# One branch with two program variants, a rotation behind an accumulator copy, and four projections moved by a chunk

**Profiler page.** How to read it: one execution, slowest core, us unless ns; L and a number is a source line. 1 busy time by engine, 2 the same in 40 slices (tenths; PEclk the granted TensorE clock), 3 DMA queues, 4 the chain that set the end, 5 groups by cost and what they waited for, 6 DMA issues and landing times.

```text
span 430.1 us, 7386 instructions
## 1 busy us (share of the span) xinstructions
PE 381.2 (89%) x2820; PEld 149.6 (35%) x2820; DVE 274.1 (64%) x574; ACT 332.7 (77%) x422; POOL 138.7 (32%) x195
## 2 busy tenths in 40 slices
PE   4778869799997999898979989999999899999994
PEld 4445314124321142212112221211223466565663
DVE  4869895998430419998104499996422766666665
ACT  1277866796797979999979999999998556666660
POOL 5640375065045040303020040200202354646452
PEclk9889988699998999999999999999999999999999
DMA  6600002000380000116300002120000000101011
GB/s 165 172 0 2 3 22 72 11 0 2 71 150 4 27 0 2 50 50 114 84 27 2 27 24 75 49 75 2 24 2 2 24 2 0 51 0 52 0 51 49
DMA packets 28364, 16.53 MB, mean 38 GB/s; under 512 B 18848, under 2 KB 25760, under 8 KB 28320
## 3 DMA queue, kind: packets, MB, share of 16 engines
q1 hardware_dynamic: 27744, 15.73, 14.0%
q10 hardware_dynamic: 576, 0.21, 0.2%
HBM read 6.50 MB, written 2.10 MB: 20 GB/s over the span
## 4 chain that ended last, share of the span: by engine, by line
PE 35%; ACT 28%; DVE 18%; issue 13%; POOL 2%; DMA 1%; POOLq 0%; DVEq 0%; ACTq 0%
ACT probs L602 27%; PE pp L1200 12%; PE pp L1153 7%; PE pp L1216 5%; PE pp L1132 4%; PE pp L1086 3%; DVE yden L807 2%; PE pp L1005 2%; POOL probs L500 2%; DVE rb L350 1%; DVE ra L355 1%; DVE ra L360 1%; DMA x<-in_L_attn_x_dram 1%; DVE ra L717 1%; DVE nvb L642 1%
## 5 line engine op out<-in xcount | busy, mean ns | idle before, releaser
L602 ACT ACTIVATE probs<-pp 128x1024 f32<-128x1024 f32 x272 | 252.3, 1134 | 24.1 <-PE pp L1132 23.8
L1153 PE MATMUL pp<-probs,vst 128*32 128x512 f32 (+3 forms) x1280 | 150.9, 555 | 8.9 <-POOL probs L500 5.9
L500 POOL TENSOR_SCALAR_AFFINE_SELECT probs<-probs 128x256 f32<-128x256 f32 (+1 forms) x112 | 55.0, 509 | 231.2 <-ACT probs L602 228.7
L1132 PE MATMUL pp<-stacks 64*128 64x512 f16 (+3 forms) x640 | 99.1, 359 | 19.8 <-issue 5.4
L1132 PEld LDWEIGHTS pp<-stacks 64*128 64x128 f16 x640 | 24.8, 94 | 143.5 <-ACT probs L602 114.8
L528 POOL TENSOR_TENSOR probs<-probs 128x512 f32<-128x512 f32 x28 | 42.7, 1525 | 35.7 <-ACT probs L623 35.6
L1200 PE MATMUL pp<-xh,qkv 128*128 128x512 f16 x128 | 48.5, 379 | 1.4 <-DVE probs L973 1.4
L1200 PE MATMUL pp<-xl,qkv 128*128 128x512 f16 x128 | 48.5, 379 | 0.0
L1153 PEld LDWEIGHTS pp<-probs,vst 128*32 128x32 f32 x1280 | 27.5, 110 | 58.1 <-issue 41.8
L944 DVE COPY yraw<-pp 128x512 f32<-128x512 f32 x16 | 10.9, 689 | 57.0 <-PE pp L1153 57.0
L614 ACT ACTIVATE probs<-pp 128x512 f32<-128x512 f32 x32 | 19.1, 597 | 30.7 <-PE pp L1200 30.5
(11 more groups left out here) (142 smaller groups left out, 361.1 us busy)
## 6 DMA issues: line engine op xcount, KB each, us to landing
x<-in_L_attn_x_dram SPq DMA_DIRECT2D x4, 512.0 KB, 5.5
w<-in_L_ffn_w_gate_up_dram SPq DMA_DIRECT2D x8, 256.0 KB, 2.7
ynum<-yraw SPq DMA_DIRECT2D x16, 128.0 KB, 2.7
yden<-yraw SPq DMA_DIRECT2D x16, 128.0 KB, 3.0
out_dram<-x SPq DMA_DIRECT2D x3, 512.0 KB, 3.2
w<-in_L_ffn_w_proj_dram SPq DMA_DIRECT2D x4, 256.0 KB, 2.7
out_dram<-x SPq DMA_DIRECT2D x4, 128.0 KB, 1.8
wqkv<-in_L_attn_Wq_dram SPq DMA_DIRECT2D x1, 256.0 KB, 6.2
```

What stands on the lines that cost most here:

```text
L500: nc.gpsimd.affine_select(out=d, in_=d, compare_op=ALU.is_ge, fill=0.0, base=0, pattern=[[0, d.shape[1]], [1, BLK]], channel_multiplier=-1 ...
L602: nc.scalar.activation(probs_v[:, n % PRING, 2 * p:2 * p + 2, :], pair(SLOT[("S", n, p)])[:, :, :], ACT.Exp, scale=exp_scale).then_inc(pro ...
L1132: ins = mm(pair(SLOT[u])[:, j, col:col + CH - q0], kst[rows, i, BLK * s:BLK * (s + 1)], qst[rows, c % 2, RATIO // 2 * i + p, q0:CH], start ...
L1153: ins = mm(acc(i)[32 * r:32 * r + 32, q0:CH], vst[:, s, i, :], probs_v[:, n % PRING, bank, col:col + CH - q0], start=s == 0, stop=n == LAS ...
```

**Old kernel.**

- time, median of 3 runs: 432.65 us (430.44 to 433.29)
- the profiled execution: its own time: 431.88 us
- its span: 430.1 us
- TensorE matmul busy: 381.2 us, 89% of the span
- ScalarE busy: 332.7 us, 77%
- VectorE busy: 274.1 us, 64%
- GpSimd busy: 138.7 us, 32%
- exponentials (line 602): 272 of 1134 ns, 252.3 us
- chain that ended last: PE 35%, ACT 28%, DVE 18%, issue 13%

**Computes.**

```python
xn = layernorm(x)
q, k, v = xn @ Wq + bq, xn @ Wk + bk, xn @ Wv + bv      # 16, 4, 4 heads of 16
q_r = rope(q / (norm(q) + 1e-6) * alpha * 4)            # per head
k_r = rope(k / (norm(k) + 1e-6))
attn = softmax(where(causal, q_r @ k_r.T / 4, -inf))
y = (attn @ v) @ Wo + bo
h = silu(xn @ Wg.T) * (xn @ Wu.T)                       # Wg, Wu, Wp ternary per group of 64
out = x + y + rms_norm(h) @ Wp.T
```

**Patch.** TensorE and VectorE branch on `big` once. Each has its part of the program twice, with the row maxima and without, and takes one of the two: TensorE from the first transposes of x on, VectorE from the start of the plan on. The rotation of chunk 1 (rope_b) stands behind the copy of chunk 0's first accumulator. The projections of blocks 12 to 15 stand in chunk 2 at its steps 1, 3, 5 and 9 instead of in chunk 1 at its steps 11, 13, 15 and 17, and GpSimd's copy of their values after the first group of chunk 2.

```diff
-Q_STEP = {11: 12, 13: 13, 15: 14, 17: 15}
+Q_STEP = {1: 12, 3: 13, 5: 14, 9: 15}
...
-        if c == 1 and n - first[c] in Q_STEP:
+        if c == 2 and n - first[c] in Q_STEP:
             plan.append(("Q", Q_STEP[n - first[c]]))
...
-                if kind == "c" and c == 1 and i == RATIO - 1:
+                if kind == "c" and c == 2 and i == 0:
                     values(NCH - 1)
...
             dve.wait_ge(big_ready, 1)
             big = nc.vector.value_load(bigf[0:1, 0:1], min_val=0, max_val=1)
-            for e in plan:
+            def attend(large):
+
+                for e in plan:
...
                 elif e[0] == "R":
                     c = e[1]
-                    with nc.vector.If(big > 0):
+                        if large:
                         row_maxima(c)
...
                     if e[1] == 0:
                         squares(1)
                         rope_a(1)
-                        rope_b(1)
...
                         nc.vector.tensor_copy(yraw[:, i % 2, :], acc(i)).then_inc(acc_out, 1)
-                        if c == 2 and i == 0:
+                            if c in (0, 2) and i == 0:
                             rope_b(c + 1)
...
+            linked = count[0]
+            with nc.vector.If(big > 0):
+                attend(True)
+            done, count[0] = count[0], linked
+            with nc.vector.Else():
+                attend(False)
+            assert count[0] == done
...
             keep_warm(WARM[0])
-            x_turn(0, pp[:, 0, :])
...
             pe.wait_ge(big_ready, 1)
             big = nc.tensor.value_load(bigf[0:1, 0:1], min_val=0, max_val=1)
...
+            def project_and_attend(large):
+
+                x_turn(0, pp[:, 0, :])
...
-                    with nc.tensor.If(big > 0):
+                        if large:
                         if c:
                             n0 = min(n for n, st in enumerate(steps) if st[0] == c)
                             pe.wait_ge(probs_ready, UBASE[n0])
...
+            with nc.tensor.If(big > 0):
+                project_and_attend(True)
+            with nc.tensor.Else():
+                project_and_attend(False)
```

More of the change, by code:

```diff
@@ new lines, in attend @@
+            def attend(large):
+                for e in plan:
+                    if e[0] == "T":
+                        _, c, k = e
+                        if e not in BY_ACT:
+                            dve.wait_ge(turned, NT * c + UNITS.index(k) + 1)
+                            turn_out(nc.vector.tensor_copy, c, k, pairh(SLOT[e])).then_inc(turned_out, 1)
+                        if c and k == UNITS[-1]:
+                            normalise(0, 0)
+                            if c == 1:
+                                normalise(0, 1)
+                                squares(2)
+                                rope_a(2)
+                                rope_b(2)
+                    elif e[0] == "R":
+                        c = e[1]
+                        if large:
+                            row_maxima(c)
+                    elif e[0] == "S":
+                        if e[1] == 0:
+                            squares(1)
+                            rope_a(1)
+                    elif e[0] == "O":
+                        _, c, half = e
+                        dve.wait_ge(xbo_ready, c + 1)
+                        dve.wait_ge(o_psum, 2 * c + half + 1)
+                        b0 = BPC * c + 2 * half
+                        rows = x[:, b0:b0 + 2, :]
+                        nc.vector.tensor_tensor(rows, pair(SLOT[e])[:, 0, :].rearrange("p (n c) -> p n c", c=C), rows,
+                                                ALU.add).then_inc(o_out, 1)
+                        if half:
+                            if c == 1:
+                                squares(c + 2)
+                                rope_a(c + 2)
+                            pieces(c + 1, 0)
+                    elif e[0] == "N":
+                        normalise(e[1], 0)
+                    elif e[0] == "M":
+                        scale_h(pair(SLOT[e])[:, 0, 0:128])
+                    elif e[0] == "W":
+                        u = e[1]
+                        dve.wait_ge(w_turned, u + 1)
+                        src = pair16(SLOT[e])
+                        if u == 0:
+                            ins = nc.vector.tensor_copy(wguT[:, :, 0:F], src.rearrange("p (a h) -> p a h", a=2))
+                        elif u == 1:
+                            ins = nc.vector.tensor_scalar(wguT[:, :, F:2 * F], src.rearrange("p (a h) -> p a h", a=2),
+                                                          hscale[:, 0:1], None, ALU.mult)
+                        else:
+                            ins = nc.vector.tensor_copy(wpT[:, :, :], src.rearrange("p (h c) -> p h c", c=C))
+                        ins.then_inc(w_turned_out, 1)
+                    elif e[0] == "V":
+                        n = e[1]
+                        c, i, kind = steps[n]
+                        if n == LASTV[(c, i)]:
+                            dve.wait_ge(values_done, n + 1)
+                            p = RATIO * c + i
+                            if p >= 2:
+                                dve.wait_ge(y_in[i % 2], 32 * (p // 2))
+                            nc.vector.tensor_copy(yraw[:, i % 2, :], acc(i)).then_inc(acc_out, 1)
+                            if c in (0, 2) and i == 0:
+                                rope_b(c + 1)
+                            if c + 1 < NCH and i == 1:
+                                rope_c(c + 1)
+                            if i == 2 and c == NCH - 1:
+                                normalise(c, 0)
+                            if i == RATIO - 1 and 0 < c < NCH - 1:
+                                normalise(c, 1)
+                            if i < RATIO - 1:
+                                pieces(c, i + 1)
@@ L1088, in out_projection @@
                 ins.then_inc(o_psum, 1)
[L1091 to L1112, removed]
-                    with nc.tensor.If(big > 0):
-                        if c:
-                            n0 = min(n for n, st in enumerate(steps) if st[0] == c)
-                            pe.wait_ge(probs_ready, UBASE[n0])
-                        else:
[L1118 to L1126, removed]
-                        for s, q0, col in parts_of(n):
[L1128 to L1143, removed]
-                    if n in MASKED:
-                        pe.wait_ge(masked, MASKED[n])
-                    else:
-                        pe.wait_ge(probs_ready, UBASE[n + 1])
-                    for s, q0, col in parts_of(n):
-                        for r in range(RATIO):
-                            bank = r
-                            if kind == "c":
-                                bank, col = r % 2, 2 * BLK * (r // 2)
-                            ins = mm(acc(i)[32 * r:32 * r + 32, q0:CH], vst[:, s, i, :],
-                                     probs_v[:, n % PRING, bank, col:col + CH - q0],
-                                     start=s == 0, stop=n == LASTV[(c, i)])
-                    ins.then_inc(values_done, 1)
-                elif kind == "O":
-                    out_projection(e[1], pair(SLOT[e]), (2 * e[2], 2 * e[2] + 1))
-                elif kind == "M":
-                    pe.wait_ge(maxima_ready, 1)
-                    mm(pair(SLOT[e])[:, 0, 0:128], ra[:, 0:128], identf[:, :], start=True, stop=True).then_inc(maxima_psum, 1)
-                elif kind == "W":
-                    u = e[1]
-                    pe.wait_ge(w_quant, NPIECE)
-                    dst = pair16(SLOT[e])
-                    for k in range(16):
-                        if u < 2:
-                            a, r = divmod(k, 8)
-                            col = (8 * u + r) * C + 128 * a
-                        else:
-                            ht, dt = divmod(k, 2)
-                            col = 2 * F // 128 * C + dt * F + 128 * ht
-                        ins = nc.tensor.transpose(dst[:, 128 * k:128 * (k + 1)], wq[:, col:col + 128], identb[:, :])
-                    ins.then_inc(w_turned, 1)
@@ new lines, in project_and_attend @@
+            def project_and_attend(large):
+                x_turn(0, pp[:, 0, :])
+                pe.wait_ge(wqkv_in, 48)
+                for pb in range(FIRST_Q // 2):
+                    for p in TURN_AHEAD[pb]:
+                        if p >= 2:
+                            pe.wait_ge(xh_ready, p - 1)
+                        x_turn(p, pp[:, p % 2, :])
+                    pe.wait_ge(xT_ready, pb + 1)
+                    for b in (2 * pb, 2 * pb + 1):
+                        if b >= 4:
+                            pe.wait_ge(qkv_ready, b - 3)
+                        qkv_block(b, qkv_bank(b))
+                        if b >= 4:
+                            qkv_bias(qkv_bank(b))
+                    if pb == 1:
+                        pe.wait_ge(bias_ready, 1)
+                        for b in range(4):
```

(86 more changed lines are left out.)

**Predicted.** ScalarE's exponentials run nearly back to back, so gaps left by other engines set the time. Gains of 2 + 4.3 + about 0.5 = 6.8 us, from 432.65, give 426.0 us, range 421.5 to 430.5.

**Outcome.** New time over old: 1.0079, so slower.

| | before | after |
|---|---|---|
| median of 13 runs each, us | 432.06 | 435.13 |
| lowest and highest, us | 428.27 to 433.53 | 434.39 to 435.47 |
| ratio, with 95% interval | | 1.0079 (1.0054 to 1.0104) |
| the profiled execution, its span, us | 431.88, 430.1 | 435.13, 433.3 |
| TensorE matmul busy, us | 381.2 | 381.3 |

The changed kernel is 0.8% slower, outside the range of the prediction. No engine has more instructions; the loss is in waits, and in VectorE, whose same 574 instructions take 3.1 us longer. ScalarE does the same 272 exponentials in the same order in both kernels, so the starts of chosen ones, read from the timelines, tell where the time went. The chunks begin with exponentials 1, 21, 73 and 157; numbers 67 and 136 stand 6 and 21 exponentials ahead of the next chunk's first.

The account below looks back on a forecast made before the run.

Parts of the forecast that it names:

- the move of the projections: Chunks 1 and 2: four projections at 1.56 us each on TensorE; chunk 1 wins about what chunk 2 loses, counted 0.
- the way to the other side: Chunk 1 stays held by VectorE, chunk 2 pays 7.6 us for the projections, VectorE's jump takes more than priced: 434 us.
- VectorE's jump: Just before chunk 0's copies, on the path: costs about 2 us, delays chunk 1's transposes too, so 4 becomes 2.
- The copy ahead of the rotation: Chunk 0: ScalarE idles 3.71 us as the accumulator copy follows chunk 1's rotation; at most 4 us can come back.
- The 0.5 us counted for matmuls no longer at the low clock: TensorE: matmuls no longer run at the low clock, a gain of about 0.5 us.
- TensorE's gaps at the starts of chunks 2 and 3: TensorE waits 2.42 and 2.70 us there; with one branch both go, 2.0 + 2.3 = 4.3 us won.
- TensorE's single branch: Before the first transposes: it falls into TensorE's idle time there; no cost was counted.

**Why the prediction was wrong.**

The changed kernel takes 0.8% more time (ratio 1.0079, 1.0054 to 1.0104) where 426.0 us, 1.5% less, were predicted. The main cause is the move of the four projections, which costs about 6 us: with them back in chunk 1 and all else as changed, the kernel took 430.32 us instead of 435.13, and moved alone they made the kernel before 1.8% slower. The second is VectorE's one branch, with which the first exponential started 5.45 us later; alone it made the kernel before 1.1% slower, and moved into idle time in the changed kernel it gave 431.46 us. What the change wins, 8.4 us (3.45 + 2.32 + 2.63), doesn't cover the two.

- **The step that failed: the move of the projections was put at 0, as "chunk 1 wins about what chunk 2 loses". It cost 5.9 us.** That takes TensorE for the limit of chunk 1's middle, where it was 9.78 us busy of 10. But the output projection's bank comes free only after VectorE's addition to x, and VectorE ended the rotation before it at 104.52 us, together with TensorE (104.61), so that nothing was to be won by giving TensorE less. The projections filled that wait and kept TensorE's clock up. Without them TensorE waited 5.81 us, then ran at a granted clock of 0.68 in the next 10 us, and VectorE itself came later: its addition stood 30.9 us after chunk 1's first exponential instead of 29.0, mostly because the rotation's last step took 3.50 us instead of 2.20. Chunk 1 got 2.25 us longer instead of shorter. How much of this each of the three makes is not separated. In chunk 2, where ScalarE runs back to back, the projections cost 3.69 us. The prediction named the way to the other side, at 434 us: chunk 1 held by VectorE, chunk 2 paying 7.6 us, a dearer jump. Its first and last parts were right; chunk 2 paid half of that, and that chunk 1 would lose was not in it.
- **VectorE's jump, priced like TensorE's long jumps at 2 us: mis-sized, it cost 5.4 us.** TensorE's own two waits, 2.42 and 2.70 us, were already above the price. The jump itself was 3.41 us on issue, in place of a 0.57 us wait. The rest is what the prediction left out: TensorE idled 3.04 us for it and came back at the lower clock level (0.50 of full speed from 46 to 51 us), with the last transposes, a projection and the first scores still to do ahead of the first exponential. In two other kernels with the same jump, the kernel before with VectorE's one branch alone and the changed kernel with the projections back in chunk 1, it was 4.3 and 3.9 us, with a granted clock of 0.57 and 0.70 there.
- **The copy ahead of the rotation: right.** At most 4 us in chunk 0 were counted; chunk 0 got 3.45 us shorter, and the rotation moved alone made the kernel before 0.07 to 0.65% faster. Chunk 1's transposes now wait 1.71 us for VectorE's split, the limit that was foreseen. The 0.5 us counted for matmuls no longer at the low clock can't be told apart from these 3.45.
- **TensorE's gaps at the starts of chunks 2 and 3: right, a little low.** 4.3 us were counted, 4.95 came back (2.32 + 2.63). TensorE's single branch cost nothing at its place: it waited 3.63 us there for its first input, against 3.52 before. No kernel had this branch alone; the borders are shorter in the four kernels with it and in none of the others.
- **The sum.** Predicted -6.8; the stretches give 5.45 - 3.45 + 2.25 - 2.32 + 3.69 - 2.63 + 0.20 = +3.19 us between the two profiled executions, and the medians +3.07 us.

**What to carry to other kernels.**

Work that an engine does while it would wait costs little or nothing, and shows as busy time all the same. Before moving it, look at which engine the next wait would end on if it were gone, whether the new place has such a wait too, and what other engines' work will then fall together. A branch over a long stretch of program cost 2.1 to 3.4 us here where it stood on the path: put it where its engine is idle, and if it can't be, price also what its waiters lose in clock.

**What was not expected of the hardware.**

- VectorE's jump over one program variant took 3.41 us in each of the three kernels that had it on the path, with one instruction packet in the stretch; ahead of chunk 0's norms the same jump lengthened a wait for ScalarE from 3.12 (3.22 in the changed kernel) to 3.81 us only.
- Two idle times of TensorE, 3.04 and 5.81 us, were each followed by a stretch at a low granted clock (0.50 in 46 to 51 us, 0.68 in 110 to 120 us), and so cost more than their length. In the first case 3.4 us on VectorE became about 5.4 us at ScalarE.
- VectorE's instructions get longer beside GpSimd's long ones. In chunk 1 two steps of VectorE that take 0.24 us elsewhere in the same row of work took 2.07 and 2.29 us, each about as long as a GpSimd subtraction or addition beside it. VectorE's timeline of the changed kernel, then GpSimd's:

```profile
92.14 2.07 DVE L642 SCALAR_TENSOR_TENSOR nvb<-nva,nvy 128x80 f32<-128x80 f32 x1
94.24 2.29 DVE L643 SCALAR_TENSOR_TENSOR rb<-nvb,rb 128x80 f32<-128x80 f32 x1
```

```profile
91.97 2.14 POOL L511 TENSOR_TENSOR xl<-xT,xh 128x1024 f16<-128x1024 f32 x1
94.07 2.37 POOL L516 TENSOR_TENSOR x<-x,bo 128x1024 f32<-128x1024 f32 x1
```

The kernel before has such a pair too, on the two steps that met GpSimd's there (L710 and L711, 2.07 and 2.25 us). The next such subtraction, from 105.10 us in the changed kernel, falls on the last step of chunk 2's rotation (four additions, L360), which took 3.50 us; with the projections alone, from 101.74 us, 3.93 us; before it began at 105.42 us, after the rotation's end, and the step took 2.20 us. The Trainium skill, "Advanced Engine Details and Errata", section "Mode Summary", says that VectorE's second SBUF port is shared with GpSimd and that the two block each other in some modes. The rows agree in time; no run here took GpSimd's work away, so that the port makes it is argued, not shown.
